# A new prologue order and a new row attention order in a fused vision-tower kernel, with the softmax weighting left on VectorE

**Trace summary.** One profiled execution on the slowest core, in us unless ns is written; L12 is line 12 of the kernel. 1 busy time (PEld: TensorE's weight loads), 2 busy tenths in 40 slices (PEclk: granted clock), 3 DMA queues, 4 the chain that ended last, 5 costly groups with the idle time before them and its releaser, 6 DMA issues.

```text
span 752.9 us, 15840 instructions
## 1 busy us (share of the span) xinstructions
PE 673.3 (89%) x5229; PEld 620.8 (82%) x5229; DVE 499.9 (66%) x1620; ACT 377.6 (50%) x785; POOL 282.1 (37%) x197
## 2 busy tenths in 40 slices
PE   0968999999999999999999999999996686179998
PEld 0967899999999999999999999999985554078877
DVE  3776676868677686866868676685784557861156
ACT  1343555555656555555555556555343433673343
POOL 2012544653556455365644536564001301340000
PEclk9999999999999999999999999999999779579999
DMA  9973072442616334271533517150040108300012
GB/s 246 239 176 114 1 201 75 127 127 69 188 26 176 83 112 133 62 192 36 162 99 96 138 57 195 52 145 9 1 118 13 32 0 240 96 1 1 0 44 84
DMA packets 56649, 74.67 MB, mean 99 GB/s; under 512 B 5203, under 2 KB 54055, under 8 KB 56615
## 3 DMA queue, kind: packets, MB, share of 16 engines
q1 hardware_dynamic: 55239, 72.80, 35.2%
q10 hardware_dynamic: 1376, 1.42, 0.7%
HBM read 69.34 MB, written 4.85 MB: 99 GB/s over the span
## 4 chain that ended last, share of the span: by engine, by line
PE 80%; DVE 7%; SPq 5%; ACT 3%; DMA 2%; issue 2%; POOL 0%; DVEq 0%
PE ps L792 29%; PE ps L949 9%; PE ps L979 9%; PE ps L941 5%; PE ps L1204 4%; SPq L338 3%; PE ps L831 3%; PE ps L855 2%; PE ps L1247 2%; PE ps L818 2%; PE ps L844 2%; PE ps L1216 2%; PE ps L1122 2%; PE ps L866 2%; PE ps L1132 2%
## 5 line engine op out<-in xcount | busy, mean ns | idle before, releaser
L464 POOL TENSOR_TENSOR x_lo<-x_raw,x_hi 128x1512 fp32r<-128x1512 f32 (+1 forms) x43 | 149.8, 3483 | 267.3 <-DVE patch L1465 107.3
L792 PE MATMUL ps<-x_hi,w_hi 128*128 128x378 f32 (+1 forms) x576 | 182.1, 360 | 22.5 <-DVE x_hi L1310 18.8
L792 PE MATMUL ps<-x_lo,w_hi 128*128 128x378 f32 (+1 forms) x384 | 132.8, 346 | 0.0
L792 PE MATMUL ps<-x_hi,w_lo 128*128 128x378 f32 (+1 forms) x384 | 132.3, 345 | 0.0
L792 PEld LDWEIGHTS ps<-x_hi,w_hi 128*128 128x128 f32 x576 | 106.9, 193 | 24.6 <-issue 20.1
L1561 DVE BATCH_NORM_STATS2 stats<-tok 126x6 f32<-126x256 f32 x160 | 63.1, 420 | 50.6 <-ACT tok L598 50.6
L949 PE MATMUL ps<-qk,pe_t 128*126 128x112 f32 x640 | 82.4, 271 | 0.0
L979 PE MATMUL ps<-spread,tok 126*128 126x112 f32 (+1 forms) x640 | 77.7, 276 | 2.4 <-DVE spread L1619 2.4
L979 PEld LDWEIGHTS ps<-spread,tok 126*128 126x128 f32 x640 | 73.8, 192 | 5.5 <-DVE spread L1619 5.4
L949 PEld LDWEIGHTS ps<-qk,pe_t 128*126 128x126 f32 x640 | 76.7, 190 | 0.0
L792 PEld LDWEIGHTS ps<-x_lo,w_hi 128*128 128x128 f32 x384 | 73.7, 192 | 0.5
(11 more groups left out here) (290 smaller groups left out, 1201.1 us busy)
## 6 DMA issues: line engine op xcount, KB each, us to landing
x_raw<-in_x SPq DMA_DIRECT2D x32, 756.0 KB
x_raw<-in_x SPq DMA_DIRECT2D x16, 792.0 KB
x_raw<-in_x SPq DMA_DIRECT2D x64, 94.5 KB
x_raw<-in_x SPq DMA_DIRECT2D x32, 112.2 KB
x_raw<-in_x SPq DMA_DIRECT2D x32, 99.0 KB
h_rows<-tower_rows SPq DMA_DIRECT2D x18, 127.0 KB
out_rows<-y_rows SPq DMA_DIRECT2D x18, 126.0 KB
tower_rows<-patch SPq DMA_DIRECT2D x16, 129.0 KB
```

The source lines that it names most:

```text
L464: pool.tensor_tensor(x_lo[:, 0:KFULL, c:c + n], x_raw[:, 0:KFULL, c:c + n], x_hi[:, 0:KFULL, c:c + n].bitcast(F32), ALU.subtract).then_inc ...
L792: mm = pe.matmul(ps[:, m, 0:w], wt[:, k, P * m:P * m + P], xt[:, k, c:c + w], start=(i == 0), stop=(i == NPR - 1))
```

**Starting point.**

- time, median of 3: 753.88 us (753.37 to 756.11)
- time of the profiled execution: 754.39 us
- its span: 752.9 us
- mean granted TensorE clock: 0.961
- busy: PE, DVE, ACT, POOL: 89%, 66%, 50%, 37%

**Reference program.**

```python
def _L0_attn_ref(x):
    scores = jnp.einsum('bid,bjd->bij', x, x)
    attn = jax.nn.softmax(scores, axis=1)
    return jnp.einsum('bij,bjd->bid', attn, x)

h = _L0_tok_ref(x, ...)                     # convolution, local and global attention: [128, 17, 256]
h = jnp.concatenate([jnp.broadcast_to(cls_tok, (h.shape[0], 1, h.shape[2])), h], axis=1)
h = h + _L0_attn_ref(_layernorm(h, axis=-1))
h = h + _L0_ffn_ref(_layernorm(h, axis=-1), w_router, w_fc, w_gate, w_proj)   # 16 experts, top 2
```

**Modification.** Prologue: the first image block is loaded alone, and the second and third are issued when it has landed; the first block of the second group is issued earlier than the other weights. ScalarE rounds the first block before it issues the other weight loads. VectorE makes the low part of the weights ahead of the small end pieces. The first convolution block starts with the high-by-high products of both halves and takes the low parts behind them. The low parts of two blocks (third of group 0, first of group 1) go from VectorE to GpSimd.

Row attention: TensorE's list takes the mix of a tile before the products of the tile that lies four further on, with the turns one tile further ahead, and the two lots interleave at their border. The router's columns ride along with the rows: both tiles' arrays are 274 wide, ScalarE copies the product's 16 router columns twice (once scaled by the row's deviation), the sum adds them with the rows, and the copy of the mix's router columns, its semaphore and one addition of logits are gone. The reciprocal and the weighting stay one behind the other on VectorE.

The diff; left out are the array widths, the semaphore's declaration, step counts and the slices 0:CW in the loads of the rows.

```diff
--- before.py
+++ after.py
@@ -66,6 +66,7 @@
 ES = E * TS
 EARLY_NORMALS = 14
 CW = C + 2
+HW = CW + E
 LO_SLOTS = 8
 EH = ES // 2
 NEG = 1e30
...
@@ -367,11 +368,15 @@
             def row(n, done):
                 sp.dma_start(rows[n][:, :], a[n].rearrange("(o c) -> o c", o=1).broadcast_to([P, C])).then_inc(done, 16)
 
-            for j in range(NB):
-                load(0, j)
+            load(0, 0)
+
+            sp.wait_ge(raw_in[0], RAW)
+            load(0, 1)
+            load(0, 2)
             weight(gwkv, "ga_wkv", class_in)
             row("ga_ln_kv_g", class_in)
             weight(router, "w_router", class_in)
+            load(1, 0)
             weight(wq, "la_wq", late_in)
             weight(gwq, "ga_wq", late_in)
             for t, n in ((proj, "la_proj_w"), (mod_w, "mod_w"), (gproj, "ga_proj_w")):
@@ -381,9 +386,8 @@
 
             sp.dma_start(patch[:, 0:C], a["cls_tok"].rearrange("o t c -> (o t) c").broadcast_to([P, C]))\
                 .then_inc(tok_row_in, 16)
-            for g in (1, 2):
-                for j in range(NB):
-                    load(g, j)
+            for g, j in ((1, 1), (1, 2), (2, 0), (2, 1), (2, 2)):
+                load(g, j)
             sp.wait_ge(tok_row_made, 2)
             sp.dma_start(scratch_img[:, 0:TOK:TOK - 1, :], patch[:, :].unsqueeze(1).broadcast_to([P, 2, CW]))\
                 .then_inc(patch_out, 16)
@@ -454,11 +458,12 @@
             n += 2 + E
             assert n == MASKS
 
-            def split_lo(g, j):
+            def split_lo(g, j, begun=None):
 
                 c, n = BLKS[j]
 
-                begun = 2 * (NB * g + j - NB - 2)
+                if begun is None:
+                    begun = 2 * (NB * g + j - NB)
                 pool.wait_ge(lo_made, NB * g + j)
                 pool.wait_ge(hi_made, 2 * NB * g + 2 * j + 1)
                 pool.tensor_tensor(x_lo[:, 0:KFULL, c:c + n], x_raw[:, 0:KFULL, c:c + n],
@@ -472,7 +477,8 @@
                                   x_hi[END_LO:P, KFULL + 1, c:c + n].bitcast(F32), ALU.subtract).then_inc(lo_made, 1)
 
 
-            pool.wait_ge(lo_made, NB + 2)
+            split_lo(0, 2, begun=0)
+            split_lo(1, 0, begun=2)
             split_lo(1, 2)
 
 
@@ -492,11 +498,15 @@
 
             pool.wait_ge(conv_done, NG * 2 * NB)
             pool.memset(h_rows[:, NT - 1, :], 0.0).then_inc(pad_zero, 1)
-
-            for t in range(0, NT, 2):
+            pool.memset(n_rows[:, :, C:CW], 0.0).then_inc(pad_zero, 1)
+
+            def normal(t):
                 pool.wait_ge(p2v, LOT_KNOWN[lot_of(t)])
                 pool.tensor_scalar(n_rows[0:R, t, 0:C], h_rows[0:R, t, 0:C], h_rows[0:R, t, C:C + 1], row_rstd[0:R, t:t + 1],
                                    ALU.subtract, ALU.mult).then_inc(rows_normal[0], 1)
+
+            for t in range(0, NT, 2):
+                normal(t)
 
             for t in range(NT):
                 pool.wait_ge(hi_rounded, t + 1)
@@ -647,12 +657,13 @@
                 if nxt:
                     front_keys(g + 1)
 
+            split_hi(0, 0)
             act.dma_start(col_vectors[:, :, :], a["cols"]).then_inc(fold_in, 16)
             act.dma_start(wkv[:, :, :], mpn(a["la_wkv"])).then_inc(fold_in, 16)
             act.dma_start(rows["la_ln_kv_g"][:, :],
                           a["la_ln_kv_g"].rearrange("(o c) -> o c", o=1).broadcast_to([P, C])).then_inc(fold_in, 16)
-            for j in range(NB):
-                split_hi(0, j)
+            split_hi(0, 1)
+            split_hi(0, 2)
             for n in range(4):
                 conv_move(0, 0, n)
             split_hi(1, 0)
@@ -682,33 +693,13 @@
                 act.activation(n_rows[0:R, t, 0:C], h_rows[0:R, t, 0:C], ACT.Identity, bias=row_shift[0:R, t:t + 1],
                                scale=row_rstd[0:R, t:t + 1]).then_inc(rows_normal[1], 1)
 
-            def route_move(t):
-
-                act.wait_ge(added, t + 1)
-                act.activation(logit[0:R, t, :], ps[0:R, 4 + t % 2, C:C + E], ACT.Copy).then_inc(mix_routed, 1)
-
-            def attention(lot, between, end):
-                lo, hi = LOTS[lot][0], LOTS[lot][-1] + 1
-                if lot == 0:
-                    act.wait_ge(p2v, LOT_KNOWN[0])
-                    for t in (1, 3):
-                        normal(t)
-                    for t in range(3):
-                        rows_move(t)
-                for i in range(lo, end):
-                    if lot == 0 and i % 2 == 0 and i + 5 < hi:
-                        normal(i + 5)
-                    if i + 3 < hi:
-                        rows_move(i + 3)
-                    if lo + 4 <= i:
-                        route_move(i - 4)
-                    if i < hi:
-                        act.wait_ge(max_found, i + 1)
-                        act.activation(n_rows[0:R, i, C:C + E], ps[0:R, 2 + i % 2, R:R + E], ACT.Copy)\
-                            .then_inc(nw_moved, 1)
-                        act.activation(s_slots[0:R, i % 4, :], s_slots[0:R, i % 4, :], ACT.Exp, scale=-1.0,
-                                       bias=soft2[0:R, i % 4, 0:1], accum_out=soft2[0:R, i % 4, 1:2]).then_inc(exped, 1)
-                    between(i)
+            def weigh(t):
+
+                act.wait_ge(max_found, t + 1)
+                act.activation(h_rows[0:R, t, CW:HW], ps[0:R, 2 + t % 2, R:R + E], ACT.Copy, scale=row_std[0:R, t:t + 1])
+                act.activation(n_rows[0:R, t, CW:HW], ps[0:R, 2 + t % 2, R:R + E], ACT.Copy).then_inc(nw_moved, 1)
+                act.activation(s_slots[0:R, t % 4, :], s_slots[0:R, t % 4, :], ACT.Exp, scale=-1.0,
+                               bias=soft2[0:R, t % 4, 0:1], accum_out=soft2[0:R, t % 4, 1:2]).then_inc(exped, 1)
 
             def beside_early(i):
                 if i == 0:
@@ -722,17 +713,28 @@
                         class_ctx_move(1, m)
                 if i == 9:
                     class_agg(1)
-                if i == LATE:
-                    act.wait_ge(p2v, LOT_KNOWN[1])
-                    normal(LATE + 1)
-                    rows_move(LATE)
-                if i == LATE + 1:
-                    rows_move(LATE + 1)
-                if i == LATE + 2:
-                    rows_move(LATE + 2)
-
-            attention(0, beside_early, LATE + 4)
-            attention(1, lambda i: None, NT + 4)
+
+            act.wait_ge(p2v, LOT_KNOWN[0] + 1)
+            normal(1)
+            rows_move(0)
+            normal(3)
+            rows_move(1)
+            rows_move(2)
+            normal(5)
+            rows_move(3)
+            for i in range(LATE):
+                weigh(i)
+                if i + 4 < LATE:
+                    rows_move(i + 4)
+                if i % 2 == 1 and i + 6 < LATE:
+                    normal(i + 6)
+                beside_early(i)
+            act.wait_ge(p2v, LOT_KNOWN[1] + 1)
+            normal(LATE + 1)
+            for t in LOTS[1]:
+                rows_move(t)
+            for t in LOTS[1]:
+                weigh(t)
             act.wait_ge(p2v, GATE_MAX)
             act.activation(gt1[0:R, :, :], gt1[0:R, :, :], ACT.Exp).then_inc(gate_exp, 1)
             def normal2(t):
@@ -1056,9 +1058,32 @@
                 return last
 
 
-            pe.wait_ge(w_split, W_SPLIT)
+            def conv_first():
+
+                c, w = BLKS[0]
+
+                def mm(m, wt, xt, k, start=False, stop=False):
+                    return pe.matmul(ps[:, m, 0:w], wt[:, k, P * m:P * m + P], xt[:, k, c:c + w], start=start, stop=stop)
+
+                pe.wait_ge(w_split, 1)
+                pe.wait_ge(hi_made, 1)
+                for m in range(2):
+                    for k in range(KFULL):
+                        mm(m, w_hi, x_hi, k, start=(k == 0))
+                pe.wait_ge(w_split, W_SPLIT - 2)
+                for m in range(2):
+                    for k in range(KFULL):
+                        mm(m, w_lo, x_hi, k)
+                pe.wait_ge(w_split, W_SPLIT)
+                pe.wait_ge(lo_made, 1)
+                for m in range(2):
+                    for k in range(KFULL):
+                        mm(m, w_hi, x_lo, k)
+                    mm(m, w_hi, x_hi, KFULL)
+                    mm(m, w_hi, x_hi, KFULL + 1, stop=True).then_inc(conv_done, 1)
+
+            conv_first()
             pe.wait_ge(masks_made, MASKS)
-            conv_part(0, 0, NPR)
             pe.wait_ge(fold_in, 48)
             turn_keys(0, wkv)
             value_bias(0, wkv, "la_ln_kv_b")
@@ -1066,7 +1091,7 @@
                 last = pe.matmul(ps[:, 5, 0:1], mean_ones[:, :], cols["class_emb"][:, m:m + 1],
                                  start=(m == 0), stop=(m == 1))
             last.then_inc(pre, 1)
-            conv_part(0, NPR, NPR)
+            conv_part(0, 2 * NPR, 6)
             pe.wait_ge(class_in, 48)
             turn_keys(1, gwkv)
             value_bias(1, gwkv, "ga_ln_kv_b")
@@ -1075,10 +1100,10 @@
             last.then_inc(pre, 1)
             pe.wait_ge(pre_v, WV_SCALED)
```

(184 more changed lines are left out.)

**Effect.** The kernel now needs 0.73% less time.

The changed kernel takes 749.72 us (median of 7; 749.04 to 753.74). Beside it, on the same chip, the kernel before had a median of 756.11 us over all of its runs. The ratio is 0.9927 with a 95% interval of 0.9899 to 0.9955: faster by 0.7%, a little over 5 us, where 740 us had been forecast. The profiled execution took 750.3 us, span 748.8 us, mean granted TensorE clock 0.961.

What follows compares the result with a forecast made beforehand. TensorE was taken to bound the steady loop, so savings count only where it stands still. From 753.9 us, 6 us off in the prologue and 8 us in the row attention gave about 740 us, range 733 to 747.

Steps and rivals of the forecast that it cites:

- The row attention gains about 8 us: Row attention after the loop: filled gaps about 7 us, interleaving of the late three tiles about 2 us, taken as 8 us.
- The gap in each tile is filled by the mix ahead of the products: Row attention, slow stretch: mix first and turns one tile further on fill 0.68 us for some 10 of 16 tiles.
- The first image block lands 3 to 4 us sooner: Prologue: with block 0 alone in the queues beside the convolution weights, ScalarE gets it 3 to 4 us before 12.56 us.
- 11 had been forecast: Prologue: the first product needs only the high parts, so TensorE starts near 11 us instead of 18.75 us.
- VectorE loses two splits of 2.8 us and gains by it: Prologue: VectorE's chain decides; two block splits, each about 2.8 us with small pieces, go to GpSimd, shortening that chain.
- The prologue gains 6 us: Before the steady loop: sooner first block, lost splits and less waiting for images on VectorE, taken as 6 us off.
- 8 for the head start: Prologue: TensorE's earlier start, put at 8 us, of which the forecast counted only part in its 6 us.
- 3 for the late images: Prologue: second and third blocks start later, a share of 3 us set against the head start.
- The wait of TensorE that the forecast pointed to: First group's setup: TensorE later stands 5.4 us for VectorE's window sums, so VectorE's own chain decides the prologue's gain.
- one way to come out slower: Whole kernel: 6 us lost and up to 4 us added if three named conditions hold, about 758 us; slower 0.03.

**Why the prediction was wrong in size: half of the sum had the wrong sign.**

The forecast was 740 us, 6 us from the prologue and 8 us from the row attention. The kernel took 749.7 us, and the kernel before 756.1 us beside it.

- **The row attention gains about 8 us: right.** Between the last exponential of the local attention and that of the routing lie 81.0 us before and 73.6 us after. With the new row attention alone, under the old prologue, it was 72.5 us, and that kernel took 745.5 us, 0.9863 of the kernel before.
- **The gap in each tile is filled by the mix ahead of the products: right as far as the traces show, with less in it than forecast.** In the kernel before, TensorE did turn, products, mix, and stood ahead of the products of the sixteen early tiles for 10.6 us in 13 waits, nine of them of 0.71 us. In the changed kernel the mix runs while ScalarE moves the turned rows, and these waits are 6 with 6.4 us in all, so 4.2 us went where about 7 had been put down. With the old order of turns, moves and mixes in the early lot they were 13 with 12.1 us, the distance between the two exponentials grew to 84.9 us and the kernel took 762.2 us, 0.63% slower than the kernel before. Part of the gain is the clock: in that kernel the granted clock was 0.50 in 605 to 625 us, in the changed kernel 0.94 and 1.00. A kernel with each mix behind the products and turns took 74.6 us between the exponentials, but there too the mix stands between a turn and the next products, so it says nothing on this step.
- **The first image block lands 3 to 4 us sooner: wrong.** ScalarE took it up at 11.32 us instead of 12.56, and TensorE began at 12.99 us where 11 had been forecast. In return the queues moved 142 GB/s in 10 to 15 us instead of 271, since the second and third block were not issued until the first was in, and the third was taken up at 27.18 us instead of 25.64.
- **VectorE loses two splits of 2.8 us and gains by it: wrong.** While GpSimd made those low parts, some of VectorE's operations stood. An operation on 128x1 numbers took 3.27 us instead of 0.16, and ended when GpSimd's did. The hold-ups (3.1 us there, 2.3 us in two scalings that took 2.93 us instead of 0.62, 1.9 us in three more small operations) sum to 7.3 us, against 5.8 us of work taken away. And the first of the two splits bought almost nothing: in its place VectorE stood 4.05 us for the router's weight, and went on at 29.68 us where it had done so at 30.04 us. Yet with the splits back on VectorE the kernel took 749.6 us: the hold-ups were not the only limit.
- **The prologue gains 6 us: this is the step that failed.** It cost some 4 us, and the 6 us not gained and these 4 us are the 10 us between 740 and 749.7: VectorE's first statistic behind the window sums came at 50.95 us instead of 47.33, and the end of the loop at 570.6 us instead of 566.8. The forecast took the head start of TensorE and VectorE's lost splits for gains, and its own terms (8 for the head start, 3 for the late images) leave 5 rather than 6. The main cause is that VectorE's chain (folding the norms' factors into the key and value weights, then the window sums) became later by two limits side by side, TensorE's new list and GpSimd's splits.

TensorE's side, shown by a run. The engine began 5.8 us sooner, but what it needed next, images, weights and ScalarE's moves, still came at 21 to 30 us, so it stood still between 22.4 and 29.9 us. Its granted clock, 1.00 in the kernel before from 10 to 45 us, fell to 0.50 in 25 to 30 us (1.2 of 2.4 GHz) and was 0.72 in 30 to 35 us. The new list also puts six products of the second image block, which wait for ScalarE, ahead of the second half of the folding products, which VectorE's folding takes up. The number that shows it: with the loads issued at once and the splits on VectorE, the new list alone kept the kernel at 0.9897 of the kernel before (end of the loop at 571.8 us, clock 0.50 from 25 to 35 us). Putting only TensorE's list back gave 0.9839, 745.3 us, with the end of the loop at 566.5 us and the clock at 1.00 throughout 20 to 40 us. The intervals of the two ratios overlap (0.9841 to 0.9954 and 0.9766 to 0.9912), but the single times don't (746.6 to 752.8 us and 744.3 to 745.4 us), and all seven kernels with the new list end the loop at 570.6 us or later, all three without it at 566.8 us or sooner. Between these two kernels the folding products ended 5.5 us later, 3.0 us by what stood ahead of them and 2.5 us by the clock. Whether the early start would cost anything with the old order behind it was not run.

Here are the stretches of the prologue (length, busy us of PE, PEld, DVE, ACT, POOL, granted clock, DMA share, GB/s), first of the kernel before and then of the changed kernel:

```profile
25.00:30.00 5.00, 5.00 (x35) 4.71 (x34) 3.17 (x4) 2.97 (x4) 0.00 (x0) 1.00 0.76 199
```

```profile
25.00:30.00 5.00, 0.10 (x1) 0.14 (x1) 0.94 (x3) 2.82 (x4) 1.21 (x1) 0.50 1.09 275
30.00:35.00 5.00, 5.00 (x27) 4.83 (x27) 4.89 (x7) 0.14 (x1) 4.29 (x3) 0.72 1.10 280
```

VectorE's side, read from the changed kernel's trace. The wait of TensorE that the forecast pointed to (5.4 us for the window sums) was read rightly as VectorE's chain, but what feeds and holds up that chain was not asked. It goes on where the router's weight has landed, in the kernel before without a wait and in the changed kernel behind one:

```profile
30.04 0.62 DVE L1315 TENSOR_SCALAR gwv_fold<-gwkv,col_vectors 128x256 f32<-128x256 f32 x2
29.68 2.93 DVE L1342 TENSOR_SCALAR gwv_fold<-gwkv,col_vectors 128x256 f32<-128x256 f32 x2 [4.05 <-DMA router<-in_w_router]
```

From there to the end of the window sums VectorE works without a break in the changed kernel, 20.5 us against 16.5 us before: 7.3 us of hold-ups, less the second split (3.0 us) and a wait of 0.4 us ahead of it. So in this trace the 3.6 us at the statistic are VectorE's own, and TensorE's folding products, ready at 35.18 us just as VectorE came to them, cost it about 0.1 us. Where the splits are back on VectorE, it waits 2.9 us for these products at half the clock, and the statistic comes no sooner. By this reading each limit hides the other.

As for the clock, the page "TensorE: Matmul & The Clock Gate" of the Trainium skill, section "What's actually happening", says that "the default state is throttled, and activity releases the throttle"; the trace agrees behind the standing still, with 0.50 there and 1.00 once the engine had worked again, from 35 us on. Ahead of the first product the record says 1.00 in both kernels, yet the first products follow each other every 0.33 us and later ones every 0.18 us, so the granted clock of that stretch is not what the products show.

The forecast named one way to come out slower: a starved third block, splits that cost more on GpSimd, and an attention in which each tile waits for its mix, 758 us. The first two happened, the third did not.

What stays open: how the 4 us divide between late transfers, hold-ups of VectorE, the order of TensorE's list and its clock. With the loads issued at once, or the splits back, or both, the time stayed where it was, and no kernel had TensorE's old list with the splits on GpSimd. And the kernel with each mix behind the products and turns had a median of 754.0 us that its row attention, 1 us longer, doesn't explain.

**What to carry to other kernels.**

An engine that starts earlier gains nothing if the transfers behind it are what it waits for next; look at when the second and third inputs land before moving the first product ahead, count what the clock takes when it then stands, and keep steps that wait for another engine from standing ahead of products that are needed first. In a loop over tiles, put the work of a different tile (here the mix) between a turn and the products that come next, so that it runs while another engine moves the turned rows. Work moved to an idle engine is free only if the two don't hold each other up; the first thing to look for is a tiny operation with a long duration.

**What the runs showed of the hardware that I had not expected.**

GpSimd held VectorE up whole instructions at a time. From the timelines of GpSimd and VectorE in the changed kernel:

```profile
41.93 3.62 POOL L469 TENSOR_TENSOR x_lo<-x_raw,x_hi 128x1584 fp32r<-128x1584 f32 x1 [7.42 <-ACT x_hi L532]
```

```profile
42.10 0.15 DVE L1285 TENSOR_SCALAR small<-newton 128x1 int32<-128x1 int32 x1
42.29 3.27 DVE L1288 TENSOR_TENSOR newton<-small 128x1 f32<-128x1 f32 x1
```

The operation ended at 45.56 us, GpSimd's at 45.55. The operations on one column before it, started at 41.91 and 42.10, took 0.15 us each, the second while GpSimd's ran; with the split back on VectorE the same operation took 0.16 us. The page "SBUF — State Buffer" of the Trainium skill, section "Who interferes with whom", says that a VectorE operation with two inputs in SBUF contends with a GpSimd operation that reads SBUF, and that the ports which the two share are an exclusive lock; the trace agrees, as the 3.27 us operation reads two and the 0.15 us one reads a single tensor.
